# Softmax scaling moved from VectorE to ScalarE in a two-layer attention kernel

### What does this kernel compute?

```python
x = x + _layernorm(attn_1(_layernorm(x)))
x = x + _layernorm(block_2(_layernorm(x)))
# attn_1, all 8 sequences, 16 heads
q, k, v = h @ wq, h @ wk, h @ wv
attn = jax.nn.softmax(einsum('bqhd,bkhd->bhqk', rms_norm(q), rms_norm(k)), axis=-1)
out = einsum('bhqd,hde->bqe', attn @ v, wo)
# block_2: the same with biases, rotary q and k, scores / sqrt(128), a causal mask;
# then experts: gelu(x @ we1 + be1) @ we2 + be2, weighted by the top 2 gates
```

### What does the change do?

VectorE keeps the reciprocal of the row sums. The scaling of the probabilities becomes two ScalarE copies with a scale per partition, placed in each unit's ScalarE list; in the plain units the exp of head 2 stands ahead of the scaling of head 1. TensorE's list is the same.

```diff
@@ -602,6 +602,13 @@
                                           bias=neg_max[:, h, t:t + 1], accum_out=row_sum[:, h, t:t + 1])
                 last.then_inc(exp_done, 1)
 
+            def normalise(U, h, layer):
+                act.wait_ge(inv_done, 4 * U + h + 1)
+                for t in range(NT):
+                    n = T if layer == 0 or t else P
+                    last = act.activation(probs[:, h, t, 0:n], probs[:, h, t, 0:n], ACT.Copy, scale=inv_sum[:, h, t:t + 1])
+                last.then_inc(probs_done, 1)
+
             def copy_v(U, t, V):
                 act.wait_ge(proj_done, 6 * V + 5 + t)
                 if t == 0:
...
@@ -651,12 +658,16 @@
                 exp_head(U, 0, 0)
                 square(V, 1)
                 exp_head(U, 1, 0)
+                normalise(U, 0, 0)
+                exp_head(U, 2, 0)
+                normalise(U, 1, 0)
                 copy_probsT(U, 0, 0)
                 square(V, 2)
                 copy_probsT(U, 1, 0)
-                exp_head(U, 2, 0)
+                normalise(U, 2, 0)
                 exp_head(U, 3, 0)
                 o_high(U, 0, 0)
+                normalise(U, 3, 0)
                 square(V, 3)
                 copy_probsT(U, 2, 0)
                 copy_probsT(U, 3, 0)
...
@@ -750,11 +773,15 @@
                 copy_qkT(U, 3, 1)
                 exp_head(U, 0, 1)
                 exp_head(U, 1, 1)
+                normalise(U, 0, 1)
+                exp_head(U, 2, 1)
+                normalise(U, 1, 1)
                 copy_probsT(U, 0, 1)
                 copy_probsT(U, 1, 1)
-                exp_head(U, 2, 1)
+                normalise(U, 2, 1)
                 exp_head(U, 3, 1)
                 o_high(U, 0, 1, heads)
+                normalise(U, 3, 1)
                 copy_probsT(U, 2, 1)
                 copy_probsT(U, 3, 1)
                 o_high(U, 1, 1, heads)
...
@@ -968,14 +999,9 @@
                     last = dve.tensor_reduce(neg_max[:, h, 1:2], ps_s[h % 2][:, T:2 * T], axis=X, op=ALU.max, negate=True)
                 last.then_inc(max_done, 1)
 
-            def normalise(U, h, layer):
+            def invert_sum(U, h):
                 dve.wait_ge(exp_done, 4 * U + h + 1)
                 dve.reciprocal(inv_sum[:, h], row_sum[:, h]).then_inc(inv_done, 1)
-                dve.wait_ge(inv_done, 4 * U + h + 1)
-                for t in range(NT):
-                    n = T if layer == 0 or t else P
-                    last = dve.tensor_scalar(probs[:, h, t, 0:n], probs[:, h, t, 0:n], inv_sum[:, h, t:t + 1], None, ALU.mult)
-                last.then_inc(probs_done, 1)
 
             def o_low(U, pair, layer, heads=0):
                 dve.wait_ge(o_high_done, 2 * U + pair + 1)
...
@@ -1083,16 +1109,16 @@
                 low_qkT(U, 3, 0)
                 scale_qk(V, 0)
                 row_max(U, 1, 0)
-                normalise(U, 0, 0)
+                invert_sum(U, 0)
                 sum_squares(V, 1)
-                normalise(U, 1, 0)
+                invert_sum(U, 1)
                 row_max(U, 2, 0)
                 scale_qk(V, 1)
                 sum_squares(V, 2)
                 row_max(U, 3, 0)
-                normalise(U, 2, 0)
+                invert_sum(U, 2)
                 scale_qk(V, 2)
-                normalise(U, 3, 0)
+                invert_sum(U, 3)
                 o_low(U, 0, 0)
                 sum_squares(V, 3)
                 scale_qk(V, 3)
```

More of the change, by code:

```diff
@@ L730, in unit_2_first @@
                 exp_head(U, 1, 1)
+                normalise(U, 0, 1)
+                exp_head(U, 2, 1)
+                normalise(U, 1, 1)
                 copy_probsT(U, 0, 1)
-                exp_head(U, 2, 1)
+                normalise(U, 2, 1)
+                exp_head(U, 3, 1)
                 copy_probsT(U, 1, 1)
-                exp_head(U, 3, 1)
+                normalise(U, 3, 1)
                 o_high(U, 0, 1, heads)
@@ L1182, in unit_2_first @@
                 low_qkT(U, 3, 1)
-                normalise(U, 0, 1)
+                invert_sum(U, 0)
                 epilogue_1_stats(b, 1)
@@ L1187, in unit_2_first @@
                 row_max(U, 2, 1)
-                normalise(U, 1, 1)
+                invert_sum(U, 1)
                 row_max(U, 3, 1)
                 epilogue_1_mean(b, 1)
-                normalise(U, 2, 1)
+                invert_sum(U, 2)
                 rotate_sum(V, 0)
                 epilogue_1_out(b, 1)
-                normalise(U, 3, 1)
+                invert_sum(U, 3)
                 o_low(U, 0, 1, heads)
```

### Where does the old version spend its time?

How to read it: one execution, slowest core, us unless ns; L and a number is a source line. 1 busy time by engine, 2 the same in 40 slices (tenths; PEclk the granted TensorE clock), 3 DMA queues, 4 the chain that set the end, 5 groups by cost and what they waited for, 6 DMA issues and landing times.

```text
span 1532.8 us, 32317 instructions
## 1 busy us (share of the span) xinstructions
PE 1464.1 (96%) x9184; PEld 1281.3 (84%) x9184; DVE 1261.6 (82%) x2878; ACT 867.4 (57%) x2329; POOL 593.7 (39%) x634
## 2 busy tenths in 40 slices
PE   5999999999999999998899999999999999999886
PEld 4888888888888887887788888888888888888775
DVE  6787667766677669999888889998888899998788
ACT  4665666656666556655454555555555455546864
POOL 3333333233333235555533333333333335443454
PEclk8999999999999999999999999999999999999999
DMA  4112211111111121222111121112111211110011
GB/s 138 63 64 74 69 59 57 55 68 68 49 67 55 68 89 64 87 68 75 63 55 68 68 82 68 62 54 82 69 55 68 82 69 69 49 55 27 2 35 62
DMA packets 57584, 98.99 MB, mean 65 GB/s; under 512 B 6736, under 2 KB 13264, under 8 KB 57552
## 3 DMA queue, kind: packets, MB, share of 16 engines
q1 hardware_dynamic: 57408, 98.55, 18.5%
q10 hardware_dynamic: 144, 0.07, 0.0%
HBM read 28.33 MB, written 4.19 MB: 21 GB/s over the span
## 4 chain that ended last, share of the span: by engine, by line
PE 75%; DVE 12%; issue 6%; ACT 4%; POOL 2%; DMA 1%; ACTq 0%; DVEq 0%; SPq 0%; POOLq 0%
PE ps_proj L1538 29%; PE ps_y L1617 10%; PE ps_s L1572 10%; PE ps_tr L1555 7%; PE ps_o L1604 6%; PE ps_tr L1591 5%; PE ps_o L1606 5%; DVE qk L959 1%; DVE rot_b L951 1%; DVE probs L977 1%; DVE scratch L941 1%; PE ps_s L1578 1%; ACT rot_b L841 1%; DMA y<-in_weights 1%; DVE neg_max L964 1%
## 5 line engine op out<-in xcount | busy, mean ns | idle before, releaser
L413 POOL TENSOR_TENSOR rot_a<-scratch,rope_sb 128x512 f32<-128x512 f32 x128 | 184.1, 1440 | 248.7 <-DVE scratch L941 127.1
L601 ACT ACTIVATE probs<-ps_s,neg_max 128x256 f32<-128x256 f32 (+1 forms) x512 | 224.4, 449 | 52.4 <-DVE neg_max L968 34.4
L1538 PE MATMUL ps_proj<-w_high,xq_high 128*128 (+1 forms) x504 | 217.3, 431 | 0.0
L1538 PE MATMUL ps_proj<-w_high,xq_low 128*128 (+1 forms) x504 | 199.4, 396 | 0.0
L1538 PE MATMUL ps_proj<-w_low,xq_high 128*128 (+1 forms) x504 | 197.8, 393 | 0.0
L977 DVE TENSOR_SCALAR probs<-probs,inv_sum 128x256 f32<-128x256 f32 (+1 forms) x512 | 173.9, 382 | 9.1
L402 POOL TENSOR_TENSOR meansq<-sumsq,eps_sum 128x4 f32<-128x4 f32 x128 | 28.0, 218 | 382.7 <-DVE sumsq L922 382.7
L1617 PE MATMUL ps_y<-w_high,oT_high 128*128 (+1 forms) x512 | 158.1, 309 | 10.3 <-DVE oT_low L989 8.1
L1572 PE MATMUL ps_s<-qkT_high 128*128 128x256 f32 (+1 forms) x512 | 161.0, 315 | 5.6 <-ACT probs L601 2.9
L1604 PE MATMUL ps_o<-probsT,v 128*128 128x256 f32 x512 | 154.2, 383 | 1.0 <-ACT probsT L585 0.6
L1555 PE MATMUL ps_tr<-ident_sb,qk 128*128 128x128 f32 x1024 | 145.7, 276 | 7.0 <-DVE qk L1295 3.4
(11 more groups left out here) (188 smaller groups left out, 3982.1 us busy)
## 6 DMA issues: line engine op xcount, KB each, us to landing
w_stage<-in_weights SPq DMA_DIRECT2D x64, 256.0 KB, 2.6
xq_high<-xT_high SPq DMA_DIRECT2D x63, 256.0 KB, 2.3
xq_low<-xT_low SPq DMA_DIRECT2D x63, 256.0 KB, 2.4
xv_high<-xT_high SPq DMA_DIRECT2D x63, 256.0 KB, 2.3
xv_low<-xT_low SPq DMA_DIRECT2D x63, 256.0 KB, 2.4
res<-in_x SPq DMA_DIRECT2D x14, 256.0 KB, 2.8
bias_sb<-in_bias_qk SPq DMA_DIRECT2D x4, 512.0 KB, 3.6
x_dram<-res SPq DMA_DIRECT2D x8, 256.0 KB, 2.0
```

The source lines that it names most:

```text
L413: pool.tensor_tensor(rot_a[:, i % 2].rearrange("p (h d) -> p h d", h=GH), scratch[:, i % 2].rearrange("p (h d) -> p h d", h=GH), cos, ALU. ...
L601: last = act.activation(probs[:, h, t, 0:n], ps_s[h % 2][:, t * T:t * T + n], ACT.Exp, bias=neg_max[:, h, t:t + 1], accum_out=row_sum[:, h ...
L1538: last = pe.matmul(dst[:], src[a][:, c, t * P:(t + 1) * P], w_cols(base, 2 * m + c, 0, GW, w), start=(n == 0), stop=(n == 5))
```

### What were the times without the change?

| | |
|---|---|
| median of 3 runs | 1533.69 us (1533.12 to 1533.77) |
| profiled execution, its span | 1532.8 us |
| TensorE busy (matmul) | 1464.1 us, 96% |
| VectorE busy | 1261.6 us, 82% |
| ScalarE busy | 867.4 us, 57% |
| GpSimd busy | 593.7 us, 39% |
| scaling of probs (L977, VectorE) | 512 instructions, 173.9 us, 382 ns mean |
| exp (L601, ScalarE) | 512 instructions, 224.4 us, 449 ns mean |
| TensorE's share of the chain that ended last | 75% (VectorE 12%, ScalarE 4%) |

### What was expected?

TensorE was taken to bound the kernel. Plain units +53 us, prologue and layer 2's epilogue +12, layer 1's epilogue giving back perhaps 8, made +57, taken as +50: 1584 us, range 1552 to 1606.

### Faster or slower?

Run time went up by 8.3%.

With the change the kernel takes 1659.91 us (median of 4 runs, 1659.44 to 1661.95) against 1533.73 us before: 1.0826 times as long, 95% interval 1.0812 to 1.084. It does lose time, but more than twice the 50 us that were forecast, and outside the range.

The account below looks back on a forecast made before the run.

Parts of the forecast that it names:

- What bounds the kernel: Plain units: TensorE, busy 538.09 of 540 us in layer 1 and 515.73 of 520 us in layer 2.
- one stall of 1.2 us in each plain unit: Plain units of both layers: TensorE waits 1.2 us for head 1's scaling behind exp of head 2; 44 x 1.2 = +53 us.
- about in time: Layer 1 plain unit: head 0, scaled only after exp of head 1, is ready about when TensorE transposes it at 408.37.
- by estimate: Layer 2 plain units: head 1 directly after head 0, head 3's scaling behind exp and output copy; again 1.2 us.
- The order of the exps: ScalarE makes exp of head 2 before scaling head 1, which TensorE needs first; head 1 is ready near 410.8 us.
- The prologue: Layer 1's 5 prologue units lose 1 us each, part of +12 us together with layer 2's epilogue.
- layer 2's epilogue: Its 7 units lose 1 us each, part of +12 us together with the 5 prologue units.
- The gain expected in layer 1's epilogue: The 8 units around it, each relieved of about 3 us of VectorE work, give back perhaps 8 us.
- The discount: Whole kernel: small slips may be absorbed between units, so the sum of +57 us is taken as +50.
- The cost of a copy: ScalarE's 512 added copies: near 0.49 us each, 0.8 us for two if they overlap somewhat.

### Why the prediction had the direction right and the size wrong

The forecast was 50 us more than before, 1584 us (range 1552 to 1606); measured were 126 us more, 1659.9.

**What bounds the kernel.** The prediction said that TensorE does, with 99% busy in the plain units, so that every late hand-over to it adds to the time. That held: the kernel got 126 us slower while VectorE fell from 82% to 68% busy and ScalarE rose only to 63%, and TensorE's wait for scaled probabilities rose from 7.7 us (for VectorE) to 85.2 us (for ScalarE).

**The main cause.** The scaling was put into ScalarE's list, and that list and VectorE's now hold things in front of what TensorE needs next. In layer 2's plain units the time went from 20.32 to 22.72 us a unit; with two places in the lists changed, and all the copies still on ScalarE, it came back to 20.58; there ScalarE's added work as such is not what costs. The whole kernel then took 1608.6 us, so these two places account for 51 of the 126 us. The larger of the two is on VectorE: head 2's reciprocal, a 0.16 us instruction, stood behind head 3's row maximum, for which VectorE waited 1.62 us until TensorE had made the scores, and behind a rotation. ScalarE's scaling of head 2 waited 1.59 us for it, the exp of head 3 stood behind the scaling, and TensorE stood 1.41 us for head 3. With only the reciprocal moved forward the kernel took 1630.4 us. The smaller is the exp of head 2 ahead of the scaling of head 1 on ScalarE; with only these exchanged it took 1636.9 us. With two more places changed in layer 1, an exp and a square put behind copies that TensorE waits for, the kernel took 1593.1 us: of the 96 us that the 44 plain units had lost, places in the lists gave back 71.

**The step that failed most: one stall of 1.2 us in each plain unit.** The prediction followed head 1 alone and made its lateness the whole loss of a unit, 44 x 1.2 = 53 us. For head 1 itself the number was fair: it had 1.2 us, and counted from the start of a layer 1 unit its transposes began 1.08 us later than before. The way there was in part luck: head 0, called "about in time", was already 0.46 us late, and between the exps of heads 1 and 2 the prediction had only the row maximum, where ScalarE was also busy with head 0's scaling; in the unit's timeline both ended at 402.84 us. And the prediction did not go on along the lists. Measured were 1.94 us a unit in layer 1 and 2.40 in layer 2, 96 us together against a forecast of 53. In layer 2 head 3 was called part of the same 1.2 us "by estimate", with the exp and the output copy in front of it, and the wait for the reciprocal ahead of that exp was not seen. In layer 1 the copies to SBUF behind the exps and scalings were left out: with the exp of head 2 put back behind the copies of heads 0 and 1 (and head 2's reciprocal where the change had it) a unit fell from 23.28 to 22.86 us, and with a square moved behind the copy of head 2 to 22.45.

**The order of the exps was seen only as a delay of the scaling.** It also delays the copies. The new order alone, with the scaling still on VectorE, made the kernel 1580.3 us, 49 us slower than before, and nothing in the forecast would have charged for that kernel.

**The prologue was taken as 1 us a unit.** It is 3.5 us (22.27 to 25.78 us), 17.6 us for the five with the start against 5. There, too, lists stand in the way: head 3's reciprocal is behind an output subtraction on VectorE, and the scaling waits 0.83 us for it. With the exps in the new order and the scaling still on VectorE the prologue was as fast as before (141.95 us to its end against 142.00), so the order alone is not the cause there; no run moved the scalings or reciprocals there, so how it splits is read, not shown. The 7 units of layer 2's epilogue, 1 us each in the forecast, added 9.3 us.

**The gain expected in layer 1's epilogue did not come.** The prediction took the 15.5 us that TensorE stood still there, beside a VectorE at 91%, as VectorE's doing, and gave back 8 us. VectorE was relieved (155.6 us busy in 170 before, 133.6 in 171 after), and the 8 units took 3.6 us more. By the traces TensorE did wait mostly for VectorE in these 8 units, 12.8 of 15.8 us, but only 5.0 us of it for the scaling. After the change it waited 4.2 us for ScalarE's scaling, 7.0 us for other results of VectorE (7.8 before), and 2.6 us for ScalarE's copies of the transposes (0.6 before). The wait changed its engine and stayed. This too is read, as no run changed that stretch.

**The discount.** The sum was +57 us, cut to +50 because slips might be absorbed between units. No kind of unit absorbed any: each took longer, 126.6 us together.

**The cost of a copy was near.** The forecast had 0.49 us for 256 columns and 0.8 us for two that overlap. Measured: 501 ns at the median and 0.90 us for a pair of 256 columns (0.79 to 0.80 for 128 and 256 columns). The Trainium skill, page "ScalarE: Activation LUTs", section "What ACT_TABLE_LOAD costs", gives about 280 ns + 0.833 ns per column with one operand per partition, 493 ns by estimate for 256 columns; the trace agrees, with 501 ns.

**The advice to move work to ScalarE.** The Trainium skill, page "Perfetto Trace Analysis", section "Optimizing Scalar/DVE Operations", says that moving work to ScalarE may make sense if VectorE is saturated. In layer 2's plain units VectorE was 89% busy (434.3 of 487 us), but TensorE was 99% busy and waited for VectorE's scaling 1.8 us in that whole stretch. By this trace there was nothing to win in the plain units, and the best arrangement that was run, 1593.1 us, is still 3.9% over the kernel before.

**What stays open.** Of the 61 us left in that arrangement, 17.5 are in the prologue and about 16 in the epilogues and layer 2's first unit, where no run moved a scaling or a reciprocal. Plain layer 1 units still take 22.45 us against 21.47, with 0.3 us waits for head 0, whose scaling stands behind the exp of head 1. Whether better places would remove this, or whether it is the price of the longer hand-over, was not tried.

### What carries over to other kernels?

- Where TensorE is full and the other engines are not, an operation moved between them should be costed by its place in each in-order list: what it waits for, and what then stands behind it. Follow every hand-over of the unit to its end, not the first late one; moving one 0.16 us reciprocal in each plain unit gave back 30 us here.
- When a scaling is split from its reciprocal, put the reciprocal right behind the work that feeds it in its engine's list, ahead of anything that waits for TensorE. In layer 2's plain units this gave 1.36 us a unit, in layer 1's nothing, as other work stood in front of the next copy there.
- A high busy share is not a reason to relieve an engine; a wait for the very operation that is moved is one, if the new place delivers it sooner. Judge such a move by the time of each kind of unit.

### What did the runs show that was not expected?

TensorE's busy time rose by 38.5 us (1464.1 to 1502.6) with the same 9184 matmuls at the same clock, and its transposes of the probabilities alone from 133.1 to 147.7 us. Matmuls in a row overlap in the trace, and each stall ends an overlap: four transposes with the next work right behind read 0.60 us, after a wait 0.65. So idle time grew by only 86 of the 125 us by which the span grew, and the idle time on the page understates here what the late hand-overs cost: 0.29 us idle before head 0's transposes, which began 0.46 us late. The ends of these rows are estimated, as the Trainium skill says (page "Perfetto Trace Analysis", section "Tensor Engine Instruction (MATMUL, LD_WEIGHTS)"); the time of a unit between two VectorE additions does not depend on them.
